# Attention decoder on eight cores: query chunks spread over the first pass, the first row maxima taken earlier, value products and sums one slot later

## The chip, the cores and the metric

One Trainium2 chip, all 8 cores. Each core computes 512 of the 4096 output rows; nothing is exchanged between cores. The time of a run is the device time of the slowest core, in microseconds (us). Engines in the rows: PE is TensorE's matrix multiply (PEld its weight load), DVE is VectorE, ACT is ScalarE, POOL is GpSimd, and SP is the engine that does nothing but start DMAs (SPq is its queue).

## What is computed

A decoder layer on `x` (4 x 1024 x 512) with a context of the same shape, 16 heads of 32 columns:

```
x = x + L0_attn(layernorm(x))          # linear attention, softmax of q by row, of k by column
x = x + L0_xattn(layernorm(x), ctx)    # causal attention on the context
x = x + L0_ffn(layernorm(x))           # int4-quantized weight plus a low-rank part
# the middle one, where the change lies:
qp = (q @ wq.T).reshape(-1, H, S, HD)
kp = (k @ wk.T).reshape(-1, H, S, HD)
vp = (v @ wv.T).reshape(-1, H, S, HD)
scores = where(causal, qp @ kp.T * scale, -1e9)
out = (softmax(scores) @ vp).reshape(-1, S, E) @ wo.T
```

The reshape does not split the columns into heads: a head is 64 consecutive rows of 512 columns, read as 1024 positions of 32 columns (16 positions a row). A core has 8 such heads.

## The kernel before, in words

Each engine has its own program, written out by hand (`block.sync`, `block.gpsimd`, `block.vector`, `block.scalar`, `block.tensor`), and they meet only at semaphores: an engine that waits holds up everything behind the wait in its own program. The change alters the order inside four of these programs (POOL's stays), and what some waits ask for.

**Before the causal attention.** The linear attention, and the products with the context, fill the first 140 us. Queries of the causal attention are made in two halves of 256 rows: `queries(half, two, i, chunks)`; one chunk is one call of `mm3`, three matmuls of 128x256 (float32 is carried as a high and a low part). The second half, 16 chunks, is not needed until the third pair of rows and is made in between the first scores: the table `PARTS` says how many chunks follow which unit. `q_high` (ACT) and `q_low` (DVE) copy it from PSUM bank 7 (`two` = 0) and bank 6 (`two` = 1) to `qres`; `store_q(2)` and `store_q(3)` (SP, L345) write it to DRAM, four DMAs of 256 KB. `load_chunks` (L357) reads queries and keys back in another layout.

**Pairs, halves, units and slots.** The 512 rows are taken as four pairs of heads (`PAIRS`, 128 rows each); a half of a pair is one head, and has eight units (`U` = 8, `NU` = 16 units a pair) of 8 rows, 128 positions. A unit has two passes. The first pass makes scores with queries on the partitions (`first_pass`, PE L1495, mask L1501), and DVE reduces them to the row maximum (L780). When a half has its eight maxima, `maxima(p, hd)` turns them: PE transposes (L1580) into PSUM (`misc`, bank 7), ACT copies the high part (L1140), DVE the low part (`nm_low`, L785), SP writes both to DRAM (L395, `nmd<-nmt`) and reads them back as two more rows of the query operand (L398, `qs<-nmd`). The second pass (`second_pass`, PE L1521, mask L1527) needs these rows (`nm_ld`), makes transposed scores with the maximum subtracted, and ACT takes exp into one of eight buffers `pt` (`unit`, L1128). PE multiplies by the values two units at a time (`values`, L1546); POOL adds the eight `pt` of a half into `total` (L518 for the first two, L525 for the other six), and PE sums `total` over the partitions (`sums`, L1566). ACT copies product and sum out (`values_out`, L1175); DVE inverts (four reciprocals, `invert`, L790) and normalizes; ACT and DVE split into high and low; PE multiplies with `wo` (`output`), DVE adds to the residual (L843) and takes the statistics of the last layernorm (L550 to L555), POOL their root (L448).

In the loop (`turn(p, more)`) a slot k (10 to 25 in each turn, `FIRST` = 10) holds on PE the second pass of one unit and the first pass of the unit one pair further on. Slot 8 and slot 16 begin a new half. In front of the loop stand the 16 units of the first pass of pair 0 alone, with the query chunks in between, and then ten slots.

```
LAG = 2
def value_units(slot):
    return (slot - LAG - 1, slot - LAG) if slot % 2 == 1 and slot > LAG else ()
PARTS = {3: 1, 4: 2, 5: 2, 6: 2, 7: 2, 8: 1, 9: 1, 10: 1, 11: 2, 12: 2}
```

**Memory.** The `pt` buffers lie over what the earlier phases used: `pt` 0 and 1 over the keys (`kres`), 2 and 3 over the queries (`qres`), 4 over the values (`vals`). So ACT waits, before unit 2 of the first half, until the queries have landed in DRAM (L1249), and before unit 4 for the values.

Of the kernel before, what the change touches and what calls it, by code (L numbers as in the profile page):

```python
# [42 lines left out]
def decoder(nc, x, cxT, Wq, Wk, WvT, Wo, bo, wqT, wkT, wvT, woT, w, bias, aT, b, ident_in, masks_in, out):  # L43
# [16 lines left out]
    LAG = 2  # L60
# [24 lines left out]
    with ctx:  # L85
# [20 lines left out]
        def over(*users):  # L106
# [8 lines left out]
            if (rest := size - (used[ctx] - before)) > 0:  # L115
# [14 lines left out]
        hn, (kres, qres, vals), pt = over(  # L130
            lambda at: pair("hn", [P, T, D], at),
            lambda at: ([pair(f"kres{i}", [P, OWN], at) for i in range(2)], pair("qres", [P, C, HALF], at),
                        sb("vals", [P, 2, D], F32, at)),
# [42 lines left out]
        misc = ps[:, 7, :]  # L176
        den_last = ps[:, 0, 0:C * R].rearrange("p (c r) -> p c r", c=C)
# [116 lines left out]
        def _(sp):  # L294
# [253 lines left out]
        def _(v):  # L548
# [234 lines left out]
            def nm_low(p, hd):  # L783
                v.wait_ge(nm_hi, 2 * p + (hd + 1))
                v.tensor_tensor(nmt[hd][:, 1, :], misc[0:U, 0:P], nmt[hd][:, 0, :], ALU.subtract).then_inc(nm_lo, 1)  # L785
# [78 lines left out]
            def turn(p, more):  # L864
                for slot in range(FIRST, FIRST + NU):
# [9 lines left out]
                    if U + 3 <= slot < U + 3 + C - 1 and more > 0:  # L875
                        invert(p, 0, slot - (U + 3))
                    if slot == NU and more > 0:
                        invert(p, 0, C - 1)
                        normalize(p, 0)
                        if p > 0:  # L880
                            output(p - 1)
                    if slot == NU + 1 and more > 0 and p > 0:
                        last_stats(p - 1)
# [10 lines left out]
                    if NU + 3 <= slot < NU + 3 + C - 1 and more > 0:  # L894
                        invert(p, 1, slot - (NU + 3))
                    if slot == NU + U and more > 0:
                        if p > 0:
                            turn_low(T + TQ + p - 1)
                        invert(p, 1, C - 1)
# [3 lines left out]
                    if more == 0:  # L903

                        if slot == U + 3:
                            for c in range(C):
                                invert(p, 0, c)
                        if slot == U + 4:
                            output(p - 1)
                            last_stats(p - 1)  # L910
                            normalize(p, 0)
                        if slot == U + 7:
                            low(p, 0)
                    if more == 0:

                        if slot == U + 5:
# [7 lines left out]
            for k in range(NU):  # L924
# [803 lines left out]
```

## Time and profile before

| | us |
|---|---|
| median of three timed runs | 276.32 (275.62 to 276.37) |
| the profiled execution | 275.49 |
| its span, on core 2, the slowest of eight | 271.9 |
| spans of the eight cores | 266.2 to 271.9 |
| PE busy | 253.0 (93%) |
| DVE busy | 165.8 (61%) |
| ACT busy | 139.5 (51%) |
| POOL busy | 118.3 (44%) |

The span runs from the first to the last instruction of a core; the rest of the profiled execution's time, 3.6 us, lies around it. The granted clock in the rows (PEclk) is 1.00 for TensorE's 2.4 GHz and 0.50 for 1.2 GHz. A row of the timeline gives start and length in us, engine, line and operation, and in brackets how long the engine had been idle and whom it waited for; an L-number is a line of the kernel before.

### The profile page before, as it was taken

How to read it: one execution, taken by the hardware profiler on the slowest of the kernel's cores; microseconds unless marked ns; L12 is line 12 of the kernel's file. 1: busy time of each engine (PE TensorE's matmuls, PEld its weight loads, DVE VectorE, ACT ScalarE, POOL GpSimd, SP SyncE). 2: the span in 40 equal slices, each digit the busy share in tenths (PEclk: the TensorE clock that was granted, in tenths of full speed). 3: DMA queues.
4: the chain of work that ended last, by engine and by line, in shares of the span. 5: the costliest groups of instructions: out<-in, count | busy, mean ns of one | idle time of the engine just before them, and what ended most of it. 6: DMA issues, size and time to landing. Idle time of an engine off the chain costs nothing.

```text
span 271.9 us, 4774 instructions; the slowest of 8 cores (266.2 to 271.9 us)
## 1 busy us (share of the span) xinstructions
PE 253.0 (93%) x1828; PEld 190.5 (70%) x1828; DVE 165.8 (61%) x310; ACT 139.5 (51%) x227; POOL 118.3 (44%) x94
## 2 busy tenths in 40 slices
PE   1999999999999999999999769999999979998995
PEld 1787878877888757879887656665666646665774
DVE  2469974852455523372468734687778945994763
ACT  3489985074111721124044933687957943775420
POOL 1466686803200240013305319688893977420320
PEclk9999999999999999999999956999999959999999
DMA  6999900404310373204979453950820000001012
GB/s 159 295 329 216 308 10 2 154 13 141 108 48 0 83 130 137 77 0 154 206 174 193 90 158 70 206 117 10 152 41 2 2 4 4 1 5 40 2 39 77
DMA packets 36470, 26.91 MB, mean 99 GB/s; under 512 B 12096, under 2 KB 28096, under 8 KB 36448
## 3 DMA queue, kind: packets, MB, share of 16 engines
q1 hardware_dynamic: 35584, 26.22, 37.4%
q10 hardware_dynamic: 864, 0.39, 0.9%
q8 instruction: 14, 0.23, 0.4%
q14 instruction: 8, 0.07, 0.1%
HBM read 19.99 MB, written 5.83 MB: 95 GB/s over the span
## 4 chain that ended last, share of the span: by engine, by line
PE 57%; DMA 10%; POOL 8%; ACT 7%; DVE 7%; SPq 5%; issue 4%; POOLq 0%; ACTq 0%; DVEq 0%
PE psum L31 10%; PE psum L33 10%; PE psum L32 9%; PE psum L1521 7%; POOL total L525 5%; PE psum L1546 5%; PE psum L1277 4%; PE psum L1495 3%; PE psum L39 3%; DMA raw<-in_L_xattn_wv_dram 2%; DMA vd<-vals 2%; SPq L290 2%; DMA qs<-nmd 2%; POOL total L518 2%; PE psum L1417 2%
## 5 line engine op out<-in xcount | busy, mean ns | idle before, releaser
L780 DVE TENSOR_REDUCE mx<-psum 128x1 f32<-128x128 f32 (+3 forms) x64 | 47.0, 748 | 26.9 <-PE psum L1501 26.2
L1128 ACT ACTIVATE pt<-psum 128x1024 f32<-128x1024 f32 (+3 forms) x64 | 41.2, 652 | 29.3 <-PE psum L1527 28.6
L525 POOL TENSOR_TENSOR total<-total,pt 128x768 f32<-128x768 f32 (+5 forms) x36 | 41.4, 1149 | 8.4 <-ACT pt L1128 3.8
L1521 PE MATMUL psum<-qs,kg 98*128 98x512 f32 (+4 forms) x96 | 34.9, 424 | 3.5 <-DMA qs<-nmd 3.2
L448 POOL TENSOR_TENSOR rstd<-mv,power 128x1 f32<-128x1 f32 x16 | 10.9, 680 | 56.1 <-DVE mv L555 56.1
L1495 PE MATMUL psum<-ks,qg 96*128 96x384 f32 (+4 forms) x96 | 29.5, 364 | 0.5 <-DVE mx L780 0.5
L1521 PEld LDWEIGHTS psum<-qs,kg 98*128 98x128 f32 x96 | 17.5, 209 | 12.8 <-issue 8.6
L1546 PE MATMUL psum<-pt,vt 128*32 128x32 f32 (+7 forms) x512 | 24.6, 307 | 0.0
L1495 PEld LDWEIGHTS psum<-ks,qg 96*128 96x128 f32 x96 | 18.2, 206 | 2.0 <-DVE mx L780 0.8
L518 POOL TENSOR_TENSOR total<-pt 128x896 f32<-128x896 f32 x6 | 12.6, 2105 | 13.4 <-ACT pt L1128 13.4
L465 POOL TENSOR_TENSOR wk_lo<-raw,wk_hi 128x2048 fp32r<-128x2048 f32 x2 | 9.2, 4615 | 18.8 <-ACT wk_hi L957 12.2
L1148 ACT ACTIVATE kg<-ks 96x512 fp32r<-96x512 f32 x16 | 17.0, 1084 | 0.0
L1501 PE MATMUL psum<-mask,identb 128*128 128x64 bf16 (+1 forms) x96 | 15.6, 217 | 0.0
L1546 PEld LDWEIGHTS psum<-pt,vt 128*32 128x32 f32 x512 | 12.3, 112 | 4.5 <-issue 0.9
L1501 PEld LDWEIGHTS psum<-mask,identb 128*128 128x128 bf16 x96 | 7.2, 103 | 11.3 <-issue 9.1
L1527 PE MATMUL psum<-mask,identb 128*128 128x64 bf16 (+1 forms) x96 | 14.9, 212 | 0.0
L790 DVE RECIPROCAL avd<-avd 128x64 f32<-128x64 f32 x28 | 14.7, 534 | 0.1
L1062 ACT ACTIVATE hT_hi<-psum 128x512 fp32r<-128x512 f32 x8 | 4.7, 598 | 17.2 <-PE psum L39 17.2
L697 DVE TENSOR_TENSOR hT_lo<-psum,hT_hi 128x512 fp32r<-128x512 f32 x8 | 5.5, 691 | 12.4 <-ACT hT_hi L1062 12.3
L31 PE MATMUL psum<-hT_hi,hn_hi 128*128 128x512 f32 x32 | 13.0, 408 | 0.0
L31 PE MATMUL psum<-hT_hi,wk_hi 128*128 128x512 f32 x32 | 12.7, 398 | 0.0
L33 PE MATMUL psum<-hT_hi,hn_lo 128*128 128x512 f32 x32 | 12.6, 392 | 0.0
(175 smaller groups left out, 652.1 us busy)
## 6 DMA issues: line engine op xcount, KB each, us to landing
ks<-qk SPq DMA_DIRECT2D x12, 256.0 KB, 6.4
qs<-qk SPq DMA_DIRECT2D x9, 256.0 KB, 4.3
raw<-in_L_attn_Wv_dram SPq DMA_DIRECT2D x4, 256.0 KB, 6.2
raw<-in_L_attn_Wo_dram SPq DMA_DIRECT2D x4, 256.0 KB, 7.0
xt<-in_x_dram SPq DMA_DIRECT2D x4, 256.0 KB, 7.9
ek<-in_L_attn_Wq_dram SPq DMA_DIRECT2D x1, 1024.0 KB, 10.6
xo<-in_x_dram SPq DMA_DIRECT2D x4, 256.0 KB, 11.0
ek<-in_L_attn_Wk_dram SPq DMA_DIRECT2D x1, 1024.0 KB, 14.5
```

Of the source, the lines that this page charges most:

```text
L31: pe.matmul(out, lh, rh, start=first, stop=False)
L32: pe.matmul(out, lh, rl, start=False, stop=False)
L33: return pe.matmul(out, ll, rh, start=False, stop=last)
L518: pool.tensor_tensor(total[hd][:, :, 8:R], probs(k - 1)[:, :, 8:R], probs(k), ALU.add).then_inc(s_two, 1)
L525: pool.tensor_tensor(out_, out_, probs(k), ALU.add).then_inc(s_add, 1)
L780: v.tensor_reduce(mx[:, k:k + 1], scores(k), mybir.AxisListType.XY, ALU.max, negate=True).then_inc(g_max, 1)
L1128: act.activation(probs(k), shifted(k), ACT.Exp, scale=SCALE).then_inc(t_exp, 1)
L1148: act.activation(out_, in_.bitcast(F32), ACT.Copy).then_inc(done, 1)
L1495: pe.matmul(out_[:, cs, :], qg[0:K, k, :], ks[p][0:K, cs, R * hd:R * hd + w_], start=True, stop=False)
L1501: last = pe.matmul(out_[:, cs, w_ - 8:w_], identb[:, :], mask[0][:, cs, :], start=False, stop=True)
L1521: pe.matmul(out_[:, cs, :], kg[0:K + 2, k, :], qs[p][0:K + 2, cs, R * hd + at:R * (hd + 1)], start=True, stop=False)
L1546: last = pe.matmul(av[HD * q:HD * (q + 1), :, at:R], vt[p][:, k, :], rhs[:, :, q, :], start=(at == 0), stop=(k % U == U - 1), skip_group_c ...
```

## The change

What it does:

- **Chunks.** `PARTS` becomes `{3: 1, 4: 1, 5: 1, 6: 2, 7: 2, 8: 1, 9: 1, 10: 1, 11: 1, 12: 1, 13: 1, 14: 2, 15: 1}`: the same 16 chunks, spread to the last unit of the first pass. `q_low(1, 0)` moves from unit 8 to unit 11, and `q_low(1, 1)` from unit 13 to behind unit 1 of the next pair's first pass; `q_high` moves accordingly on ACT, and two gathers of keys and one of queries move in between the exps. That all queries are there (`qp_lo` 4) is now asked by the first `values`, not by the first `second_pass`.
- **First maxima.** `maxima(0, 0)` is transposed into PSUM bank 5 (`first_misc`) and no longer waits for `q_low(1, 0)`. SP sends it before it waits for the values' stores, and before `load_v(0)`. SP starts the high part of all maxima once ACT has it, and waits for the low part only ahead of its own DMA.
- **Memory.** `vals` now lies under `pt` 2, a gap under 3 to 5, and `qres` under 6 and 7: ACT waits for the values' stores before unit 2, and for the queries' stores before unit 6.
- **One slot later.** `LAG` is 3, and value products run at even slots, always at the slot's end; `sums` and `values_out` go from slots 10 and 18 to 11 and 19; in the last turn `output`, `invert`, `normalize`, statistics and `last_norm` follow. The reciprocals of a half go from slots 11, 12, 13 and 16 (one each) to 12, 13 and 16 (one, one, two), `output` on DVE ahead of the last two, and the normalization from slot 16 to 17.

The diff, cut:

```diff
-    LAG = 2
+    LAG = 3
...
-            lambda at: ([pair(f"kres{i}", [P, OWN], at) for i in range(2)], pair("qres", [P, C, HALF], at),
-                        sb("vals", [P, 2, D], F32, at)),
+            lambda at: ([pair(f"kres{i}", [P, OWN], at) for i in range(2)], sb("vals", [P, 2, D], F32, at),
+                        sb("pt_gap", [P, 3, HEADS * R], F32, at), pair("qres", [P, C, HALF], at)),
...
+        first_misc = ps[:, 5, :]
...
             def maxima(p, hd):
-                sp.wait_ge(nm_lo, 2 * p + (hd + 1))
+                sp.wait_ge(nm_hi, 2 * p + (hd + 1))
                 if p > 0:
                     sp.wait_ge(nm_ld[hd], 16 * p)
                 for hl in range(2):
+                    if hl == 1:
+                        sp.wait_ge(nm_lo, 2 * p + (hd + 1))
                     sp.dma_start(nmd[hd, hl].rearrange("c u r -> u c r"), nmt[hd][:, hl, :].bitcast(F32)
...
+            maxima(0, 0)
             for t in range(TQ):
                 sp.wait_ge(st_v[t], 16)
             load_v(0)
-            maxima(0, 0)
             store_q(2)
             store_q(3)
             maxima(0, 1)
...
-                if k == U:
-                    q_low(1, 0)
                 if k == U + 1:
                     nm_low(0, 0)
-                if k == U + 5:
-                    q_low(1, 1)
+                if k == U + 3:
+                    q_low(1, 0)
             for k in range(FIRST):
                 first_pass(1, k)
+                if k == 1:
+                    q_low(1, 1)
...
             for k in range(FIRST):
                 if k == 2:
+                    for t in range(TQ):
+                        act.wait_ge(st_v[t], 16)
+                if k == 6:
                     for p in range(2, PAIRS):
                         act.wait_ge(st_q[p], 32)
+                unit(0, k)
+                if k == 0:
+                    q_high(1, 1)
...
-                return (slot - LAG - 1, slot - LAG) if slot % 2 == 1 and slot > LAG else ()
+                return (slot - LAG - 1, slot - LAG) if slot % 2 == 0 and slot > LAG else ()
...
             def maxima(p, hd):
                 pe.wait_ge(g_max, p * NU + U * (hd + 1))
                 if p == 0 and hd == 0:
-                    pe.wait_ge(qp_lo, C - 1)
+                    pe.wait_ge(vp_out, TQ)
...
-                    if slot == U + 2 or slot == NU + 2 and more > 0:
+                    if slot == U + 3 or slot == NU + 3 and more > 0:
                         sums(p, slot // U - 1)
...
-            PARTS = {3: 1, 4: 2, 5: 2, 6: 2, 7: 2, 8: 1, 9: 1, 10: 1, 11: 2, 12: 2}
+            PARTS = {3: 1, 4: 1, 5: 1, 6: 2, 7: 2, 8: 1, 9: 1, 10: 1, 11: 1, 12: 1, 13: 1, 14: 2, 15: 1}
```

SP's program, from the last values' stores to the loads for the third pair, before (the number after a name is its pair or buffer; the lines of the changed kernel are up to 7 higher: L395 is L398, L398 is L401, L407 is L410):

```order
L350 DMA vd<-vals 128x512 x2
L407 DMA vt0<-vd 128x16x32
L395 DMA nmd<-nmt0 8x16x8 x2
L398 DMA qs0<-nmd 2x16x64
L345 DMA qk<-qres_hi 128x4x128
L345 DMA qk<-qres_lo 128x4x128
L345 DMA qk<-qres_hi 128x4x128
L345 DMA qk<-qres_lo 128x4x128
L395 DMA nmd<-nmt1 8x16x8 x2
L398 DMA qs0<-nmd 2x16x64
```

and with the change:

```order
L351 DMA vd<-vals 128x512 x2
L398 DMA nmd<-nmt0 8x16x8 x2
L401 DMA qs0<-nmd 2x16x64
L410 DMA vt0<-vd 128x16x32
L346 DMA qk<-qres_hi 128x4x128
L346 DMA qk<-qres_lo 128x4x128
L346 DMA qk<-qres_hi 128x4x128
L346 DMA qk<-qres_lo 128x4x128
L398 DMA nmd<-nmt1 8x16x8 x2
L401 DMA qs0<-nmd 2x16x64
```

The first maxima stand ahead of the values' load; the four stores of queries still stand ahead of the second maxima (`nmt1`), and their data is now ready later.

PE's program in the turn of pair 1, at the sums of pair 2's first half (slots 9 and 10 of the next turn), before:

```order
L1546 MATMUL psum<-pt6,vt2 32x4x16 x4
L1546 MATMUL psum<-pt7,vt2 32x4x8 x4
L1521 MATMUL psum<-qs2,kg 128x8x56 x2
L1495 MATMUL psum<-ks3,qg 128x16x16
L1501 MATMUL psum<-mask0,identb 128x16x8
L1527 MATMUL psum<-mask1,identb 128x8x8 x2
L1580 MATMUL psum<-ident,mx 8x128
L1566 MATMUL psum<-total0,ones 32x256 x4
L1521 MATMUL psum<-qs2,kg 128x8x48 x2
L1495 MATMUL psum<-ks3,qg 128x16x24
L1501 MATMUL psum<-mask0,identb 128x16x8
L1527 MATMUL psum<-mask1,identb 128x8x8 x2
```

and with the change:

```order
L1526 MATMUL psum<-qs2,kg 128x8x56 x2
L1501 MATMUL psum<-ks3,qg 128x16x16
L1507 MATMUL psum<-mask0,identb 128x16x8
L1532 MATMUL psum<-mask1,identb 128x8x8 x2
L1587 MATMUL psum<-ident,mx 8x128
L1526 MATMUL psum<-qs2,kg 128x8x48 x2
L1501 MATMUL psum<-ks3,qg 128x16x24
L1507 MATMUL psum<-mask0,identb 128x16x8
L1532 MATMUL psum<-mask1,identb 128x8x8 x2
L1551 MATMUL psum<-pt6,vt2 32x4x16 x4
L1551 MATMUL psum<-pt7,vt2 32x4x8 x4
L1571 MATMUL psum<-total0,ones 32x256 x4
```

The sums (`total0`) now stand behind slot 10's two passes, and the last value products of the half directly ahead of them.

## Rows read from the trace of the kernel before

**Rows 1.** The head of the profile's page: span and spans of all cores.

```profile
span 271.9 us, 4774 instructions; the slowest of 8 cores (266.2 to 271.9 us)
```

**Rows 2.** Timeline of PE, core 2: start us, length us, what, [idle before <-whom].

```profile
158.41 1.19 PE L1521 MATMUL psum<-qs,kg 98*128 98x512 f32 x2 [2.95 <-DMA qs<-nmd]
...
171.04 0.49 PE L1521 MATMUL psum<-qs,kg 98*128 98x512 f32 x1
```

**Rows 3.** Timeline of SP's queue, core 2, around the first three maxima.

```profile
151.93 2.50 SPq L395 DMA_DIRECT2D nmd<-nmt  x2
155.87 0.69 SPq L398 DMA_DIRECT2D qs<-nmd  x1
...
163.42 0.66 SPq L395 DMA_DIRECT2D nmd<-nmt  x2
165.21 0.62 SPq L398 DMA_DIRECT2D qs<-nmd  x1
...
177.23 0.61 SPq L398 DMA_DIRECT2D qs<-nmd  x1
```

**Rows 4.** Timeline of DVE, core 6, end of the first pass.

```profile
154.39 0.68 DVE L749 TENSOR_TENSOR qres_lo<-psum,qres_hi 128x512 fp32r<-128x512 f32 x1
154.99 2.41 DVE L780 TENSOR_REDUCE mx<-psum 128x1 f32<-128x896 f32 x3
```

**Rows 5.** Timeline of PE, core 6: second pass, units 0, 8 and 16.

```profile
156.22 0.70 PE L1521 MATMUL psum<-qs,kg 98*128 98x512 f32 x2 [0.88 <-DVE mx L780]
...
166.02 0.49 PE L1521 MATMUL psum<-qs,kg 98*128 98x512 f32 x1
...
176.89 0.47 PE L1521 MATMUL psum<-qs,kg 98*128 98x512 f32 x1
```

**Rows 6.** Timeline of ACT, core 6: exps of units 0 and 1, then 2.

```profile
157.16 1.98 ACT L1128 ACTIVATE pt<-psum 128x1024 f32<-128x1024 f32 x2 [0.67 <-PE psum L1527]
...
160.65 0.81 ACT L1128 ACTIVATE pt<-psum 128x768 f32<-128x768 f32 x1 [1.37 <-DMA qk<-qres_lo]
```

**Rows 7.** Timeline of SP's queue, core 6: first query store, loads of maxima.

```profile
155.10 0.40 SPq L345 DMA_DIRECT2D qk<-qres_hi  x1
...
161.71 0.62 SPq L398 DMA_DIRECT2D qs<-nmd  x1
...
174.48 0.61 SPq L398 DMA_DIRECT2D qs<-nmd  x1
```

**Rows 8.** Windows of core 2: length, busy PE, PEld, DVE, ACT, POOL, PEclk, DMA, GB/s.

```profile
158.00:162.00 4.00, 3.59 (x16) 3.00 (x16) 0.71 (x2) 1.69 (x2) 0.00 (x0) 0.50 0.83 233
222.00:226.00 4.00, 4.00 (x29) 2.18 (x28) 2.04 (x5) 1.44 (x2) 3.05 (x2) 0.54 0.03 3
```

**Rows 9.** Timeline of PE, core 2: unit 16, two waits for sums, the last turn.

```profile
181.19 0.47 PE L1521 MATMUL psum<-qs,kg 98*128 98x512 f32 x1
...
184.07 0.42 PE L1566 MATMUL psum<-total,ones 128*32 128x256 f32 x4 [0.70 <-issue]
...
219.31 1.08 PE L1566 MATMUL psum<-total,ones 128*32 128x256 f32 x8 [2.44 <-POOL total L525]
220.32 0.69 PE L1521 MATMUL psum<-qs,kg 98*128 98x384 f32 x1
...
221.70 0.62 PE L1521 MATMUL psum<-qs,kg 98*128 98x320 f32 x1
...
246.81 0.50 PE L31 MATMUL psum<-wxo_hi,oT_hi 128*128 128x512 f32 x1 [0.78 <-DVE oT_lo L839]
```

**Rows 10.** Timeline of POOL, core 2: root of the variance ahead of pair 2's first sum.

```profile
208.80 0.55 POOL L448 TENSOR_TENSOR rstd<-mv,power 128x1 f32<-128x1 f32 x1 [4.07 <-DVE mv L555]
```

**Rows 11.** Timeline of DVE, core 2, slot 16 of pair 1's turn.

```profile
205.78 0.54 DVE L790 RECIPROCAL avd<-avd 128x64 f32<-128x64 f32 x1
```

**Rows 12.** Timeline of PE, core 2: the first pass begins.

```profile
140.32 0.24 PE L1495 MATMUL psum<-ks,qg 96*128 96x128 f32 x1
```

**Rows 13.** Timeline of PE, core 0: the first pass begins.

```profile
141.47 0.24 PE L1495 MATMUL psum<-ks,qg 96*128 96x128 f32 x1
```

More of the change, by code:

```diff
@@ L874, in turn @@
                         low(p - 1, 1)
-                    if U + 3 <= slot < U + 3 + C - 1 and more > 0:
-                        invert(p, 0, slot - (U + 3))
+                    if slot in (U + 4, U + 5) and more > 0:
+                        invert(p, 0, slot - (U + 4))
                     if slot == NU and more > 0:
-                        invert(p, 0, C - 1)
+                        if p > 0:
+                            output(p - 1)
+                        invert(p, 0, 2)
+                        invert(p, 0, 3)
+                    if slot == NU + 1 and more > 0:
                         normalize(p, 0)
                         if p > 0:
-                            output(p - 1)
-                    if slot == NU + 1 and more > 0 and p > 0:
-                        last_stats(p - 1)
+                            last_stats(p - 1)
                     if slot == NU + 2 and more >= 1:
@@ L893, in turn @@
                         last_shift(p - 1)
-                    if NU + 3 <= slot < NU + 3 + C - 1 and more > 0:
-                        invert(p, 1, slot - (NU + 3))
+                    if slot in (NU + 4, NU + 5) and more > 0:
+                        invert(p, 1, slot - (NU + 4))
                     if slot == NU + U and more > 0:
@@ L898, in turn @@
                             turn_low(T + TQ + p - 1)
-                        invert(p, 1, C - 1)
+                        invert(p, 1, 2)
+                        invert(p, 1, 3)
                         normalize(p, 1)
@@ L1186, in turn @@
                 for slot in range(FIRST, FIRST + NU):
-                    if slot in (U + 2, NU + 2):
+                    if slot in (U + 3, NU + 3):
                         values_out(p, slot // U - 1)
@@ L1235, in _ @@
             high_whole([wxo[0][:, :, :]], raw1[:, :, :], ld_xo, xo_hi)
-            q_high(1, 0)
             maxima(0, 0)
@@ L1240, in _ @@
             gather_k(0, 0, 0)
+            q_high(1, 0)
             gather_k(0, 0, 1)
-            q_high(1, 1)
             gather_k(0, 1, 0)
-            gather_k(0, 1, 1)
-            gather_q(1, 1)
             for k in range(FIRST):
                 if k == 2:
+                    for t in range(TQ):
+                        act.wait_ge(st_v[t], 16)
+                if k == 6:
                     for p in range(2, PAIRS):
                         act.wait_ge(st_q[p], 32)
+                unit(0, k)
+                if k == 0:
+                    q_high(1, 1)
                 if k == 4:
-                    for t in range(TQ):
-                        act.wait_ge(st_v[t], 16)
-                unit(0, k)
+                    gather_k(0, 1, 1)
+                if k == 5:
+                    gather_q(1, 1)
                 if k == 3:
@@ L1508, in second_pass @@
                     pe.wait_ge(setup_pool, 3)
-                    pe.wait_ge(qp_lo, C)
                     pe.wait_ge(vp_out, TQ)
@@ L1538, in values @@
                     if p == 0:
-                        pe.wait_ge(vp_out, TQ)
+                        pe.wait_ge(qp_lo, C)
                 if k % U == 0:
@@ L1572, in maxima @@
                 if p == 0 and hd == 0:
-                    pe.wait_ge(qp_lo, C - 1)
+                    pe.wait_ge(vp_out, TQ)
                 elif 2 * p + hd < 5:
                     pe.wait_ge(nm_lo, 2 * p + hd)
+                    if p == 0:
+                        pe.wait_ge(qp_lo, C - 1)
                 elif hd == 1:
@@ L1609, in turn @@
                 for slot in range(FIRST, FIRST + NU):
-                    if slot == U + 2 or slot == NU + 2 and more > 0:
+                    if slot == U + 3 or slot == NU + 3 and more > 0:
                         sums(p, slot // U - 1)
-                    if slot % U == 1:
-                        for n in value_units(slot):
-                            if n // NU <= more:
-                                values(p + n // NU, n % NU)
                     if slot // NU <= more:
@@ L1622, in turn @@
                         second_mask(slot % NU)
-                    if slot % U != 1:
-                        for n in value_units(slot):
-                            if n // NU <= more:
-                                values(p + n // NU, n % NU)
+                    for n in value_units(slot):
+                        if n // NU <= more:
+                            values(p + n // NU, n % NU)
                     if slot == NU + 5 and 0 < p < PAIRS - 1:
@@ L1640, in turn @@
                         output(p - 1, slot - (U + 4))
-                    if slot in (U + 2, U + 3) and more == 0:
-                        for c in ((0, 1), (2, 3))[slot - (U + 2)]:
+                    if slot in (U + 3, U + 4) and more == 0:
+                        for c in ((0, 1), (2, 3))[slot - (U + 3)]:
                             output(p - 1, c)
```

16 lines of the change are left out of this document (7 added, 9 removed).

## The prediction

> **What bounds the kernel now.** I read the page's head first: PE is busy for 93% of the span, and the eight cores differ by 5.7 us [rows 1]. With PE this full, only its few waits and its clock can give time back. So I went to PE's timeline and looked for brackets. There are three places, all behind the first 140 us.
>
> 1. Before the second pass begins, core 2's PE is idle for 2.95 us, until the first maxima have come back from DRAM [rows 2]. SP sent them at 151.93, and they were written only when their read-back was issued at 155.87; the next maxima took 163.42 to 165.21 [rows 3]. The first ones stood behind the values' load. Core 6 got its maxima in time, and there PE waits 0.88 us for DVE's maximum of unit 14 [rows 5]. That is the floor under this place.
> 2. PE waits for POOL's sums. At 219.31 this is 2.44 us; at 184.07 it is 0.70 [rows 9].
> 3. In the last turn PE waits 0.78 us for the split that `output` needs [rows 9].
>
> Behind the two long waits the granted clock is at the lower level: 0.50 in 158 to 162, 0.54 in 222 to 226 [rows 8]. Between units 0 and 8 of the second pass core 2 needs 12.63 us [rows 2], core 6 9.80 [rows 5]. So a wait with its clock costs up to 2.8 us beyond the wait itself.
>
> **The first pass.** PE loses two query chunks ahead of unit 6, and DVE loses one `qres_lo` of 0.68 us [rows 4], which moves behind the pass. Against that, DVE now stands at `q_low(1, 0)` until ACT has finished two gathers and a copy. I net this at 1.0 us. Bounds: nothing, if DVE stands as long as it wins, and 1.7, the copy and the whole wait of 1.0 or so taken together. So the second pass begins at about 155.2 instead of 156.22 [rows 5] and 158.41 [rows 2]. The first maxima are back by then: they are issued at about 149 and have nothing but the values' store ahead.
>
> **Where this wait goes.** The four query stores are now ready only when ACT has done exp 0 and `q_high`, and DVE `q_low(1, 1)`. Exp 0 starts 0.94 us behind the second pass and takes half of 1.98 [rows 5, 6]: it ends at 157.1. The two copies take some 0.6 and 0.68, so the stores start at 158.4. On core 6 the first store was issued at 155.10, and ACT was let go by the landing at 160.65 [rows 6, 7], 5.5 us later. So they land at 163.9, which is when exp 6 may start. It is wanted there at about 163.3, so this wait is short, where core 6 had 1.37 us at exp 2.
>
> The second maxima stand behind these stores on SP, and in the queue. I let them land 0.4 us behind the stores, at 164.3; from a read-back's issue to PE's start it is 2.54 us (155.87 to 158.41 [rows 2, 3]). Unit 8 starts at 166.8. PE, at core 6's 9.80 less the wait for the landing, would be ready at about 164. **So the first wait is not gone: it moves eight units on and is as long as before, 2.8 us, and the clock behind it falls.** On core 6 unit 8 started at 166.02, on core 2 at 171.04.
>
> Right behind stand the loads for pair 2, seven DMAs, and then the third maxima. From the second read-back's issue to the third's it is 12.02 us on core 2 [rows 3] and 12.77 on core 6 [rows 7]. I take 12.4. With 2.41 from there to PE (174.48 to 176.89 [rows 5, 7]), unit 16 starts at 164.3 + 12.4 + 2.4 = 179.1. This chain of DMAs holds the start of pair 1, and hides the lower clock of the half before it. Core 2 was at 181.19 [rows 9]; core 0 begins its first pass 1.15 us later [rows 12, 13], so it is at 180.25 and becomes the slowest. **Gain at this point: 0.95 us.** The bounds for the slowest core: 2.0 with 12.02 and no start offset lost, and a loss of 1 if the small copies land 2 us behind the stores.
>
> **The pair loop.** `sums` one slot later gives POOL the time of slot 10. The waits of 0.70 us and less go; POOL itself, ACT and DVE are nearly as full as PE there, so I count 0.6 for all of them (bounds 0 and 1.2). At the long wait POOL starts late: its program has the root of the variance ahead, which came at 208.80 [rows 10]. In the changed order one more reciprocal, 0.54 [rows 11], stands before the statistics, so POOL is done 0.5 later, and PE goes on at 219.8. But it has slot 10 behind it by then, which took from 220.32 to 221.70, 1.38 us at the lower clock [rows 9]. PE still waits about 1.9 us, and I let the clock fall as before. **Gain 0.9** (bounds: 0 if DVE is 1.4 later, and 2.44 + 1.4 if the wait is gone). The 0.78 us of the last turn are covered by slot 11: **0.5**, since products pushed back come due there.
>
> **Added waits.** `values` of unit 0 asks for `qp_lo` 4 at slot 4, two us after it is there: nothing. The load of the first values goes out 1.5 us later and is wanted 5 us after that; if it were late, PE would stop at slot 4. PE, ready for unit 16 before its maxima, may meet a second fall of the clock: I add 0.7 (bounds 0 and 2.8).
>
> **The sum**, in the profiled execution: 271.9 - 0.95 - 0.6 - 0.9 - 0.5 + 0.7 = 269.65. With the 3.6 us around the span that is 273.25. The median of the timed runs lies 0.8 above the profiled execution; I add half of it: **273.6 us**.
>
> **Rivals.** (a) *The second maxima come in time.* The copy has only eight rows and may not have to pass all the stores. Unit 8 then starts at 164 and unit 16, held by the same loads, at 176.8; the clock stays. That is 2.3 + 0.7 less: 270.6. Against it: in rows 3 the first maxima took 3.9 us behind one load, and 1.8 with an empty queue. The Trainium skill ("DMA: Bandwidth & Descriptors", section "Queues, rings and completion order") says that completion is not in the order of issue of one engine, since a copy may be spread over fewer of the 16 rings than the one before it; by that the small copy could pass, and the time would be this rival's 270.6. Chance 0.12.
>
> (b) *The clock holds at the sums.* A wait of 1.9 us may be short enough. The lower clock cost about 2.6 us there, by the 2.8 of the first place: 271.0. All eight cores wait there now, and I have no row of a wait of that length without a fall. Chance 0.12.
>
> (c) *No difference.* The later statistics and the reciprocals in the densest slots of DVE eat the loop's 2.0 us, and the DMA chain holds the slowest core where it was: 275.9. For it speaks that DVE has hardly a gap there. Chance 0.13.
>
> (d) *Slower.* The small copies land 2 us later than I let them, behind the stores and the first values' load, which now go out close together. Unit 16 is then at 181.1 on core 2 and 182.2 on the slowest; PE has stood idle long at both places and begins pair 1 at the lower clock, 2.8 instead of 0.7: 273.6 + 1.9 + 2.1 = 277.6. It decides from the point where unit 16 passes 180.1 on a core that begins like core 2. Chance 0.09.
>
> **How the numbers follow.** The forecast has 0.54; its own range is 271.8 to 275.4. With (a) and (b) taken in from below and (c) from above, the range is 270.0 to 276.4; it leaves out (d) and a part of (a). A measurement of this kernel can tell 0.3% from no change, 0.8 us: faster is below 275.5, slower above 277.1. Faster: forecast, (a) and (b), 0.77 with the forecast's upper tail taken off. Same: (c) and that tail, 0.14. Slower: 0.09.
>
> **What would show it.** In the changed profile: the second pass begins at about 155.2 on core 2 with no wait for `nmd`; unit 8 waits 2 to 3 us for `qs<-nmd`, and the low clock follows it; the third read-back is issued 12 to 13 us behind the second; the waits for sums of under 1 us are gone, and one of about 1.9 is left, with the low clock behind it; the cores' spans lie closer together. Wrong would be: unit 8 starting before 165 on core 2; unit 16 bound by anything but its maxima; no wait for POOL at all; or a second pass that begins at 156 or later.

## The result and the profile after

The changed kernel takes 272.86 us (median of 19 runs, 270.87 to 290.52), the kernel before 274.63 us beside it (19 runs, 273.39 to 277.01). The ratio is 0.9936, with a 95% interval of 0.9909 to 0.9963: faster, by 1.8 us. Now and then an execution of either kernel is slow as a whole, with a lower clock on one die (290.52 is one), and all ratios here leave such executions out. The 276.32 us that the prediction starts from was the median of three runs of before; over 19 it is 1.7 us lower, so the forecast is better compared as a ratio. It was 273.6 / 276.32 = 0.990.

The head of the page, the changed kernel:

```profile
span 271.1 us, 4773 instructions; the slowest of 8 cores (266.5 to 271.1 us)
```

The slowest core's span is 0.8 us shorter than before [rows 1], and in this execution the cores lie closer together: 4.6 us apart instead of 5.7. That is not a property of the kernel. Over 16 timed executions of it the cores are 6.8 us apart in the median, those of the kernel before, in the series beside the experiments, 5.1 to 5.7. Next is PE's timeline of core 2: the second pass begins (unit 0), then units 8 and 16, and the one wait for sums that is left (start and length in us, what was done, and in brackets the idle time before it and whom it waited for).

```profile
155.84 0.63 PE L1526 MATMUL psum<-qs,kg 98*128 98x512 f32 x2
...
167.29 0.73 PE L1526 MATMUL psum<-qs,kg 98*128 98x512 f32 x2 [2.23 <-DMA qs<-nmd]
...
179.31 0.74 PE L1526 MATMUL psum<-qs,kg 98*128 98x512 f32 x2 [0.92 <-DMA qs<-nmd]
...
216.98 0.64 PE L1571 MATMUL psum<-total,ones 128*32 128x256 f32 x8 [1.53 <-issue]
```

The wait of 2.95 us ahead of unit 0 [rows 2] is gone. A wait of 2.23 stands ahead of unit 8 instead, one of 0.92 ahead of unit 16, and the wait for POOL's sums is 1.53 where it was 2.44 [rows 9]. All eight cores show the same: 2.16 to 2.76 us at unit 8, 0.3 to 1.85 at unit 16 (none on core 7), 1.53 to 1.57 at the sums. "Issue" as releaser is no mistake of the kernel: these sums still wait for POOL, whose seventh sum ends 0.1 us before.

SP's queue on core 2 shows where unit 8's wait comes from.

```profile
149.26 0.65 SPq L398 DMA_DIRECT2D nmd<-nmt  x2
151.32 0.68 SPq L401 DMA_DIRECT2D qs<-nmd  x1
...
158.98 0.39 SPq L346 DMA_DIRECT2D qk<-qres_hi  x1
...
161.72 1.26 SPq L398 DMA_DIRECT2D nmd<-nmt  x2
164.99 0.64 SPq L401 DMA_DIRECT2D qs<-nmd  x1
...
168.78 1.89 SPq L410 DMA_DIRECT2D vt<-vd  x1
171.75 4.12 SPq L398 DMA_DIRECT2D nmd<-nmt  x2
177.18 0.61 SPq L401 DMA_DIRECT2D qs<-nmd  x1
```

The first maxima are back 4.5 us earlier than in rows 3 (read-back at 151.32 for 155.87). The query stores start at 158.98, where core 6 before had them at 155.10 [rows 7], and the second maxima stand behind them: their read-back is issued 3.3 us after their store, the first one 2.1 after. For the third maxima the issue of two small stores alone takes 4.12 us. The load of values ahead of them, issued at 168.78, takes 8.8 us to land.

Last, the windows (length, busy time of PE, PEld, DVE, ACT and POOL, granted clock, share of the DMA engines, GB/s) of core 4, the slowest, right behind its waits at unit 8 and at the sums, and of core 2 behind its sums.

```profile
168.00:172.00 4.00, 3.84 (x31) 3.01 (x32) 0.72 (x2) 1.46 (x2) 1.19 (x2) 0.61 0.90 210
221.00:225.00 4.00, 4.00 (x28) 2.04 (x27) 1.98 (x3) 2.35 (x4) 3.71 (x3) 0.50 0.01 2
```

```profile
218.00:222.00 4.00, 4.00 (x38) 2.73 (x37) 2.27 (x4) 2.88 (x5) 3.71 (x3) 1.00 0.01 2
```

PE is 100% busy behind both waits for sums, at 0.50 on one core and 1.00 on the other. That is the price to look for, since no bracket shows it.

**One measure for all kernels.** Each half of a pair begins with an exponential of 128x1024 (units 0, 8, 16, ...). From one to the next is the length of a half with its waits and its clock. Medians over the eight cores of one profiled execution each, in us, worked out from ACT's timeline; the first column runs from the first pass's first matmul to unit 0's exponential:

| kernel | pass to 0 | 0 to 8 | 8 to 16 | 16 to 24 | 24 to 32 | 32 to 40 | 40 to 48 | 48 to 56 |
|---|---|---|---|---|---|---|---|---|
| before | 18.3 | 10.6 | 10.6 | 10.3 | 13.2 | 10.25 | 17.35 | 10.8 |
| changed | 16.0 | 12.0 | 12.3 | 10.5 | 12.3 | 10.5 | 16.75 | 10.9 |
| e1 | 16.4 | 11.4 | 9.9 | 10.1 | 12.3 | 10.5 | 15.3 | 10.9 |
| e2 | 18.3 | 11.6 | 9.9 | 10.1 | 12.3 | 10.5 | 15.9 | 10.9 |
| e3 | 16.0 | 11.7 | 13.4 | 10.05 | 13.4 | 10.25 | 17.2 | 10.8 |
| e4 | 16.0 | 11.8 | 12.0 | 9.8 | 12.5 | 11.1 | 12.0 | 10.9 |
| e9 | 18.3 | 10.8 | 10.2 | 10.5 | 13.0 | 10.9 | 13.0 | 10.8 |
| e12 | 16.4 | 8.9 | 10.7 | 10.0 | 12.35 | 11.1 | 12.0 | 10.9 |

The change wins 2.3 us ahead of unit 0 and gives 3.1 back by unit 16; it wins 0.9 in 24 to 32 and 0.6 in 40 to 48, and loses 0.2 to 0.3 each in 16 to 24 and in 32 to 40.

The table stops at unit 56. Behind it, the cores of the kernel before need 27.7 to 27.9 us to the end of the span. In the changed kernel three cores, the slowest among them, need 27.6 to 27.7, and the other five 28.8 to 29.2: there the last store of the output lands 2.9 to 3.3 us after its issue, where it takes 1.7 to 1.8 on the three and on all cores before. Why is open.

### The profile page after: what moved, and what is told of

Its sections match the earlier page's. It is cut to its first block, busy times and chain, and to the rows that moved or that the text cites. A ratio compares the mean times of both kernels' runs of the same rounds, so it can differ in the third digit from the quotient of the medians.

```text
span 271.1 us, 4773 instructions; the slowest of 8 cores (266.5 to 271.1 us)
## 1 busy us (share of the span) xinstructions
PE 252.5 (93%) x1828; PEld 190.2 (70%) x1828; DVE 166.7 (62%) x310; ACT 140.4 (52%) x227; POOL 119.8 (44%) x94
## 4 chain that ended last, share of the span: by engine, by line
PE 67%; ACT 9%; DVE 7%; DMA 7%; issue 3%; POOL 3%; SPq 3%; ACTq 0%; DVEq 0%
PE psum L31 13%; PE psum L33 12%; PE psum L32 12%; PE psum L1526 7%; PE psum L1551 6%; PE psum L1283 4%; PE psum L1501 4%; PE psum L39 4%; DMA raw<-in_L_xattn_wv_dram 2%; DMA nmd<-nmt 2%; DMA qs<-nmd 2%; SPq L398 2%; POOL wxo_lo L468 2%; PE psum L1423 2%; DMA raw<-in_L_attn_Wo_dram 1%
## 5 line engine op out<-in xcount | busy, mean ns | idle before, releaser
L528 POOL TENSOR_TENSOR total<-total,pt 128x768 f32<-128x768 f32 (+5 forms) x36 | 41.8, 1162 | 7.9 <-ACT pt L1131 3.1
L1526 PE MATMUL psum<-qs,kg 98*128 98x512 f32 (+4 forms) x96 | 34.1, 414 | 5.7 <-DMA qs<-nmd 4.5
L451 POOL TENSOR_TENSOR rstd<-mv,power 128x1 f32<-128x1 f32 x16 | 10.8, 676 | 56.4 <-DVE mv L558 56.4
L1526 PEld LDWEIGHTS psum<-qs,kg 98*128 98x128 f32 x96 | 16.9, 202 | 14.8 <-DMA qs<-nmd 4.8
L521 POOL TENSOR_TENSOR total<-pt 128x896 f32<-128x896 f32 x6 | 12.6, 2107 | 13.3 <-ACT pt L1131 13.3
L1551 PEld LDWEIGHTS psum<-pt,vt 128*32 128x32 f32 x512 | 12.5, 114 | 4.3 <-issue 0.5
L793 DVE RECIPROCAL avd<-avd 128x64 f32<-128x64 f32 x28 | 14.0, 527 | 0.8 <-ACT avd L1178 0.8
L700 DVE TENSOR_TENSOR hT_lo<-psum,hT_hi 128x512 fp32r<-128x512 f32 x8 | 5.5, 691 | 12.4 <-ACT hT_hi L1065 12.4
## 6 DMA issues: line engine op xcount, KB each, us to landing
xo<-in_x_dram SPq DMA_DIRECT2D x4, 256.0 KB, 10.7
```

What stands on the lines that cost most here:

```text
L528: pool.tensor_tensor(out_, out_, probs(k), ALU.add).then_inc(s_add, 1)
L1526: pe.matmul(out_[:, cs, :], kg[0:K + 2, k, :], qs[p][0:K + 2, cs, R * hd + at:R * (hd + 1)], start=True, stop=False)
L1551: last = pe.matmul(av[HD * q:HD * (q + 1), :, at:R], vt[p][:, k, :], rhs[:, :, q, :], start=(at == 0), stop=(k % U == U - 1), skip_group_c ...
```

## The experiments

Twelve kernels, each beside the kernel before, whose median was 274.4 to 275.7 us there. Where microseconds of gain are named, they are the ratio's times 274.7.

### First round: the parts, one by one

**e1: query chunks back, the rest of the change kept.**

```diff
+                if k == U:
+                    q_low(1, 0)
...
-                if k == U + 3:
-                    q_low(1, 0)
+                if k == U + 5:
+                    q_low(1, 1)
...
-                if k == 1:
-                    q_low(1, 1)
...
-            PARTS = {3: 1, 4: 1, 5: 1, 6: 2, 7: 2, 8: 1, 9: 1, 10: 1, 11: 1, 12: 1, 13: 1, 14: 2, 15: 1}
+            PARTS = {3: 1, 4: 2, 5: 2, 6: 2, 7: 2, 8: 1, 9: 1, 10: 1, 11: 2, 12: 2}
```

(ScalarE's `q_high` and gathers return to their old places too.)

> The changed kernel with the query chunks, their copies and ACT's gathers back in their places of before; early first maxima, memory layout and the loop stay as changed. Theory (the four query stores, made ready late, hold the second maxima): the stores are issued near 155.5 instead of 159, unit 8 of the second pass starts near 165.5 with under 0.5 us of wait instead of 2.2 to 2.8, and the lower clock behind it is gone; the second pass begins near 155.9. Time 0.985 of before, 1.5 to 3 us less than the changed kernel. Rival (the copies of maxima are slow by themselves): unit 8 still waits 2 us or more for them, time as the changed kernel, 0.993.

**e2: before with the pair loop's part alone** (`LAG = 3`, `sums` at slot 11, VectorE's new slots).

> The kernel before with only the loop part of the change: value products, sums, copies out and reciprocals one slot later. Theory (each part gives about half of the gain): the first wait of 1.6 to 3 us ahead of unit 0 is back, the wait for POOL is 1.5 us instead of 2.44; time 0.995 of before. Rival (the loop gives everything): 0.992 to 0.994, as the whole change. Second rival (the loop part gives nothing): 1.000.

**e3: before with the first pass's part alone** (chunks, early maxima, their order on SP, buffers).

> The kernel before with only the first-pass part of the change: chunks spread, first maxima early, memory layout. Theory: no wait ahead of unit 0, 2 to 3 us at unit 8 for the second maxima, 0.5 to 1.5 at unit 16, and 2.44 us for POOL with the lower clock on all cores; time 0.997 of before. Rival (the first pass gives everything): 0.993. Second rival (moving the wait costs as much as it saves): 1.000 or above.

**e4: the changed kernel, POOL's first sum of pairs 2 and 3 ahead of the root.**

```diff
-                    if p >= 2 and k == 1:
-                        root(T + TQ + p - 2)
                     if p < PAIRS - 1:
                         unit(p, k)
+                    if p >= 2 and k == 1:
+                        root(T + TQ + p - 2)
```

> The changed kernel with one exchange on POOL: in pairs 2 and 3 the first sum goes ahead of the root of the variance. Theory (the root, which waits for DVE's statistics, makes POOL late for the sums of pair 2): pair 2's first sum starts 1.5 to 2 us earlier against its exp, PE's wait of 1.54 us for these sums is under 0.3, and the clock no longer falls there; the half behind it takes 13.7 us on every core instead of 16.8 on most; time 0.985 of before. Rival (POOL is as late from its own work): a wait of 1 us or more is left, time 0.993.

| | us | ratio | 95% |
|---|---|---|---|
| e1 | 268.65 | 0.9764 | 0.9722 to 0.9805 |
| e2 | 271.68 | 0.9871 | 0.9831 to 0.9911 |
| e3 | 274.81 | 0.9999 | 0.9974 to 1.0025 |
| e4 | 268.88 | 0.9772 | 0.9735 to 0.9809 |

None of the four ratios is where I had expected it: e1, e2 and e4 win more, and e3, at its second rival, wins less. The loop alone (e2) wins 3.5 us, more than the whole change; the first pass's part alone (e3) wins nothing. And e1 shows that the latter is two parts in one: with the chunks back, what is left of the first pass's part and the loop together win 6.5 us, 2.9 more than the loop. So it is the moved chunks, with their copies and gathers, that cost: 4.7 us by the ratios, 4.2 by the medians. The 2.9 us belong to the early maxima together with the new order of buffers, which no run takes apart; the table puts 2.0 of them ahead of unit 0 (16.37 for 18.33), where no buffer of the second pass is yet in use. In e1's SP queue, core 4, the first query store comes 4.3 us and the second read-back 3.3 us earlier than in the changed kernel (159.32 and 165.57 there):

```profile
155.06 0.39 SPq L346 DMA_DIRECT2D qk<-qres_hi  x1
...
159.91 1.27 SPq L398 DMA_DIRECT2D nmd<-nmt  x2
162.31 0.64 SPq L401 DMA_DIRECT2D qs<-nmd  x1
```

No core of e1 waits for maxima at unit 8 or at unit 16 (core 1 waits 1.27 us for a gather), and 8 to 16 takes 9.9 us for 12.3. What the chunks' move wins ahead of unit 0 is 0.3 us (16.04 for 16.37).

e4 takes the other wait away: no core waits at these sums, 40 to 48 takes 12.0 us on all eight instead of 16.75, and 32 to 40 takes 0.6 more. ACT's timeline of core 4, e4, the exponentials of units 40 and 48:

```profile
212.07 1.88 ACT L1131 ACTIVATE pt<-psum 128x1024 f32<-128x1024 f32 x2
224.05 1.02 ACT L1131 ACTIVATE pt<-psum 128x1024 f32<-128x1024 f32 x1
```

1.55 us of wait gone, 4.75 us of time gone from that half, 4.1 with what the half before it loses: more than half of the price was not in the bracket.

### Second round: do the two losses add, what is the clock's share, and can SP's order help

**e5** is e1 with e4's exchange.

> The changed kernel with both edits: query chunks, their low parts and ScalarE's gathers where they were before (as in e1), and POOL's first sum of pairs 2 and 3 ahead of the root (as in e4). Theory, two independent losses, the wait ahead of unit 8 and the wait ahead of the sums, each with the lower clock behind it: the gains of e1 (4.2 us against the changed kernel) and e4 (4.0 us) add, 264.7 us, ratio 0.964 to the kernel before; no core shows a wait over 1 us in the pair loop and the half from unit 40 to unit 48 takes 12.0 us on all cores. Rival, the two share one cause (the clock can fall only so often, or the second wait comes back because the pairs run earlier against POOL): about 268.5 us, ratio 0.977.

**e6: TensorE busy while it waits.** The matmuls are extra work; nothing reads what they write.

```diff
+            def keep_busy(n):
+                for _ in range(n):
+                    pe.matmul(misc[64:P, P:2 * P], identb[:, 64:P], mask[0][:, :, :], start=True, stop=True, skip_group_check=True)
...
+                if k == U:
+                    keep_busy(30)
                 second_pass(0, k)
...
+                    if slot == U + 3 and p == 2:
+                        keep_busy(20)
```

> The changed kernel with extra bf16 matmuls of 128 columns into unused columns of PSUM, whose results nothing reads: 30 ahead of unit 8's second pass and 20 ahead of the sums of pair 2's first half, where TensorE waits 2.2 to 2.8 us and 1.5 us. The waits for the other engines stay what they are; TensorE is only not idle in them. Theory (the larger part of a wait's price is the 1.2 GHz clock behind it): the half with the sums takes 13.7 us on all cores, as on core 2 of the changed kernel where the clock held, instead of 15.3 to 16.8; with that 3.1 us less on the slowest core, 269.8 us, ratio 0.982, and at unit 8 the clock holds too but unit 16 then waits for its read-back, so little more comes of it. Rival (the long halves come from the engines behind and not from the clock, or the clock falls all the same): as the changed kernel, ratio 0.993.

**e7: second maxima ahead of the query stores.**

```diff
+            maxima(0, 1)
             store_q(2)
             store_q(3)
-            maxima(0, 1)
```

> The changed kernel with SP's store of the second row maxima and its read-back ahead of the four query stores. Theory (unit 8 waits because the second maxima queue behind stores that wait for late chunks): the store goes at 159.9 instead of 162.1 us on core 4, the read-back is issued near 162.3 instead of 165.6 us, unit 8 waits under 0.5 us, and the kernel is some 3.3 us faster than the changed one, 269.5 us, ratio 0.981. Rival: the query stores, 3 us later, hold up the loads of pair 2's chunks, and unit 16 waits for what unit 8 no longer does: as the changed kernel, ratio 0.993, or slower, 1.00.

| | us | ratio | 95% |
|---|---|---|---|
| e5 | 266.48 | 0.9679 | 0.9644 to 0.9715 |
| e6 | 272.37 | 0.9898 | 0.9852 to 0.9945 |
| e7 | 274.58 | 0.9966 | 0.9931 to 1.0002 |

**e5:** both waits are gone at once, none is left ahead of unit 8 or of these sums, and 40 to 48 is 12.0 on all cores. The gains do not add in full: 7.1 us against the changed kernel, by the ratios, where e1 and e4 won 4.7 and 4.5 one by one (266.48 us for the 264.7 expected). In the trace three cores now wait at unit 16: 0.83, 1.06 and, on the slowest, 2.55 us, with 13.3 from unit 8 to unit 16 there. On that core SP's issue of the third maxima's two small stores takes 6.06 us:

```profile
168.94 6.06 SPq L398 DMA_DIRECT2D nmd<-nmt  x2
```

**e6** answers for the clock. PE on core 4 ahead of unit 8, and the windows of the same core behind unit 16 and behind the sums:

```profile
164.95 1.86 PE L1512 MATMUL psum<-mask,identb 128*64 128x128 bf16 x30
167.54 0.74 PE L1530 MATMUL psum<-qs,kg 98*128 98x512 f32 x2 [0.73 <-DMA qs<-nmd]
```

```profile
179.00:183.00 4.00, 3.21 (x24) 2.48 (x25) 1.16 (x3) 1.02 (x1) 1.44 (x3) 0.50 0.88 199
...
224.00:228.00 4.00, 4.00 (x38) 2.82 (x36) 2.65 (x4) 2.79 (x4) 3.71 (x3) 1.00 0.02 6
```

At the sums the theory holds to 0.1 us: 13.72 to 13.76 us on all eight cores, where the changed kernel has 13.7 on one, 15.2 on one and 16.6 to 16.8 on six. POOL is no faster, the sums come when they came; the 3.0 us are clock alone. At unit 8 the clock holds too: in 168 to 172 it is 1.00 on all cores, in the changed kernel 0.50 to 0.76. But that is given back: PE now stands longer at unit 16 (2.83 us on core 2, 0.92 in the changed kernel), and three cores then show 14.2 to 14.6 us from 16 to 24 instead of 10 to 11. Filling one wait is of no use where the next transfer is what spaces the halves. So the total came out near the rival's (0.9898, where the theory had 0.982 and the rival 0.993), with the theory's mechanism.

**e7:** the read-back is issued at 162.06 on core 4, as expected, and unit 8 waits all the same:

```profile
168.62 0.70 PE L1526 MATMUL psum<-qs,kg 98*128 98x512 f32 x2 [2.51 <-ACT pt L1131]
```

ACT's timeline of the same core says why. The exponentials of units 6 and 7 write where the query chunks lie, so they wait for the stores, which now go out at 162.73 and not at 159.32:

```profile
167.98 0.55 ACT L1131 ACTIVATE pt<-psum 128x256 f32<-128x256 f32 x2 [2.75 <-DMA qk<-qres_lo]
```

The same two places in the changed kernel, core 4:

```profile
165.26 0.55 ACT L1131 ACTIVATE pt<-psum 128x256 f32<-128x256 f32 x2 [0.75 <-DMA qk<-qres_lo]
168.16 0.73 PE L1526 MATMUL psum<-qs,kg 98*128 98x512 f32 x2 [2.76 <-DMA qs<-nmd]
```

So unit 8 has two bounds, both set by when the query stores go out: the read-back behind them and the buffers they leave. In the changed kernel the read-back is the later one, by some 2.3 us: with e7's 0.64 us from the exponential to PE, the buffers alone would have let unit 8 begin at about 165.9 (an estimate from these rows). The exchange takes the read-back away and makes the stores 3.4 us later, and then the buffers bind. The rival's mechanism shows as well: unit 16 now waits on all eight cores, 1.1 to 3.7 us. Exchanging the order does not help; earlier stores do (e1).

### Third round: what is left

**e8:** e1 with two gathers of ScalarE where the change has them.

```diff
+                if k == 4:
+                    gather_k(0, 1, 1)
+                if k == 5:
+                    gather_q(1, 1)
```

> e1 (query chunks back where they were) with ScalarE's last two gathers where the change puts them, between the exponentials of units 4 and 5. Theory (only the lateness of the query chunks, and so of the stores of their results, costs): as e1, ratio 0.976, four query stores issued from about 155, unit 8 waits under 0.5 us. Rival (the two gathers of 1.1 us between the exponentials hold ScalarE up and with it unit 8): unit 8 waits 1 us or more and the ratio is 0.985 to 0.99.

**e9:** the kernel before with e4's exchange and nothing else.

> The kernel before with nothing but POOL's first sum of pairs 2 and 3 ahead of the root. Theory (the wait of 2.44 us ahead of the sums is POOL held up by the root, which waits 3.3 us for VectorE): the first sum starts up to 3 us earlier, the sums of that half wait under 0.3 us even one slot earlier than in the changed kernel, the clock holds and the half takes 12.8 instead of 16.2 to 17.8 us: about 271.0 us, ratio 0.983. Rival (without the slot that the change gives, some 1 us of wait is left and the clock still falls): ratio 0.990 or above.

**e10:** the changed kernel with SP's loads in another order.

```diff
-            load_v(1)
             maxima(1, 0)
+            load_v(1)
```

> The changed kernel with SP's load of pair 1's values behind the third row maxima's store and read-back. In the changed kernel the issue of the two small stores takes 3.3 to 4.7 us on SP behind 7 loads of 256 KB, and 0.64 us where it comes later. Theory (the small stores wait for room behind the loads): with one load fewer ahead they go in under 3 us, unit 16's wait of 0.3 to 1.85 us is gone on all cores, and the time is 271.5 us, ratio 0.988. Rival (the six chunk loads alone fill the queue, or the issue's length is not the queue's): unit 16 waits as long as before, ratio 0.993.

**e11:** e5 with that exchange.

> e5 (chunks back and root later) with the same exchange on SP as e10. Theory: on e5's slowest core unit 16 waited 2.55 us with the clock falling behind it (13.3 us from unit 8 to unit 16 instead of 9.9); with the wait gone on all cores 264.0 us, ratio 0.960. Rival (the wait is not the load's): as e5, ratio 0.968.

**e12:** e11 with `keep_busy(7)` ahead of the first pass's last unit and `keep_busy(14)` ahead of unit 0's second pass (into `first_misc`).

> e11 with extra bf16 matmuls of 128 columns into unused PSUM columns that nothing reads, 7 ahead of the last unit of pair 0's first pass and 14 ahead of unit 0's second pass, where TensorE waits 0.49 and 0.88 us for VectorE's maxima. In e11 the stretch from unit 0's to unit 8's exponential takes 11.1 to 11.5 us on seven cores, which show the clock at 0.50 behind these two waits, and 8.9 us on the one that does not. Theory (the 2.5 us are the clock, which falls after waits of 0.49 and 0.88 us here): 8.9 us on all eight cores, unit 8 to unit 16 then 10.7 as on that one core, and the time is 1.8 us less than e11's, 263.6 us, ratio 0.958. Rival (the clock falls with busy waits too, or the read-backs are what spaces the units): as e11, ratio 0.965.

| | us | ratio | 95% |
|---|---|---|---|
| e8 | 269.63 | 0.9822 | 0.9777 to 0.9867 |
| e9 | 271.11 | 0.9872 | 0.9837 to 0.9908 |
| e10 | 271.72 | 0.9898 | 0.9856 to 0.9940 |
| e11 | 265.39 | 0.9648 | 0.9602 to 0.9694 |
| e12 | 263.32 | 0.9584 | 0.9528 to 0.9639 |

**e8:** its interval overlaps e1's, so the time alone does not decide. The trace does: stores from 155.29 on core 0, and no wait at unit 8 on any core. The gathers did not make unit 8 late.

**e9:** two statements on POOL win as much as the loop's whole part (0.9872 and 0.9871), though less than the 0.983 expected. On core 2 of e9 POOL begins the first sum at 205.95, where before the root alone came at 208.80 [rows 10], and does the root second, without a wait for VectorE:

```profile
205.95 2.10 POOL L518 TENSOR_TENSOR total<-pt 128x896 f32<-128x896 f32 x1 [3.01 <-ACT pt L1128]
208.01 0.73 POOL L448 TENSOR_TENSOR rstd<-mv,power 128x1 f32<-128x1 f32 x1
```

Here 0.92 us of wait are left on every core (I had said under 0.3), the clock holds behind it on all, and 40 to 48 takes 13.0.

**e10:** half right. The small stores are issued in 0.63 to 1.85 us instead of 3.3 to 4.7, so it was the load ahead that held SP. But they land late still (the read-back is issued 4.0 to 6.6 us after their issue began), and unit 16 waits on four cores, 0.42 to 1.80, where it had waited on seven. Its interval overlaps the changed kernel's: inconclusive in time. **e11** against e5 likewise (0.9648 and 0.9679; I had expected 0.960), but its trace shows no wait at unit 16 on any core, and at most 10.7 us from 8 to 16.

**e12:** with 21 small matmuls, all eight cores take 8.9 us from unit 0 to unit 8 (seven took 11.1 to 11.5 in e11), and the granted clock of the whole run is at least 0.999 on every core. The windows of core 3 from 156 to 159, first e11, then e12:

```profile
156.00:159.00 3.00, 3.00 (x14) 2.40 (x15) 0.66 (x3) 1.89 (x4) 0.44 (x1) 0.50 0.80 229
```

```profile
156.00:159.00 3.00, 2.83 (x19) 1.96 (x20) 1.46 (x5) 2.87 (x5) 0.93 (x1) 1.00 0.86 241
```

e12 is 4.2% faster than before. By the ratios that is 1.8 us under e11, as expected, though the two intervals overlap; from all the other kernels it is clear. How often the clock falls behind these two waits differs from run to run, though: the same waits stand in e1 and e5, and there it stayed at 1.00 on three and on four cores, where it did on one in e11. One execution does not tell the share.

## Why the prediction was right, and where it was not

The sign of the change, its size and most of its places held: -1.8 us measured; forecast were 2.3 us less span and 2.7 us less in the time. That the size came out is luck, as the parts show.

**The first pass.** The second pass was to begin at 155.2 on core 2 with no wait for `nmd`; it began at 155.84, 0.6 late, of which 0.36 is that this core begins its first pass later (140.68 for 140.32 [rows 12]). DVE did not win what I counted: PE waits 1.15 us for a maximum at 153.49, which was not in the sum. The gain ahead of unit 0 comes with the early maxima (e1), and hardly from the chunks, to which I gave 1.0 us and which win 0.3.

**Where the wait goes.** Near in every number, forecast first and measured in brackets: stores from 158.4 (158.98), unit 8 at 166.8 (167.29), a wait of 2.8 (2.23), the lower clock behind it (0.50 to 0.76 on the eight cores in 168 to 172), 12.4 us from read-back to read-back (12.19 on core 2, 13.14 on core 4), unit 16 at 179.1 (179.31) and at 180.25 on the slowest core (180.91). The slowest was core 4 and not core 0. I had the wait behind the stores in the queue, and in the changed kernel it is there: on every core the read-back is issued 0.3 to 0.4 us after the last query store has landed. The second bound, the buffers of units 6 and 7, I had as a short wait, and it is one (0.75) until the stores come still later (e7).

**"Gain at this point: 0.95 us" is the step that failed.** I set the slowest core of one execution against the slowest to come. From the first pass to unit 16's exponential the cores before needed 37.6 to 41.8 us, with core 2 at the upper end (19.66 + 12.02 + 10.14) and a median of 39.8; after, they need 39.6 to 40.9, median 40.5. Read from the slowest core alone, that is a gain of 0.9, which is the number I had; read from the median it is a loss of 0.7. With the 0.7 us that I added for a second fall of the clock, I had this part at a net gain of 0.25. Measured alone (e3) it gains nothing, 0.9999, within 0.7 us, which by itself would not contradict 0.25. On top of the loop it costs 1.8 us (the changed kernel against e2, 0.9936 and 0.9871, intervals that barely touch): the wait mended ahead of unit 0 came back, with the lower clock, ahead of units 8 and 16. Why the part costs more with the loop than without it stays open. The second fall itself is there: four cores have PEclk at 0.57 to 0.82 in 180 to 184 and take 11.2 us from 16 to 24, the other four 9.85. That is 0.7 as a mean over the cores, but 1.4 on the slowest one, for which the sum was made.

**The loop.** The three terms made 2.0 us. The waits under 1 us: 0.85 in 24 to 32, less 0.24 in 32 to 40, so 0.6 was right. The long wait: about 1.9 forecast to be left, 1.53 to 1.57 found, and the clock fell on most cores as I had let it; on core 2 it held, which was rival (b) on one core of eight. The half won 0.6 in the median, for 0.9. The last turn: 0.5 forecast, nothing found. The wait of 0.78 [rows 9] is gone, and another of 0.40 for ACT has come: 48 to 56 takes 10.87 for 10.8, and behind unit 56 the cores whose last store lands in time need 27.6 to 27.7 us for 27.7 to 27.9. Timed alone (e2), the loop wins 3.5 us (its interval allows 2.4 to 4.6), so my 2.0 were too small; over its timed executions the median core wins 2.7 us of span, the medians of its one trace add up to about 2, and the difference stays open.

**The rivals.** (a) is out: the small copy stayed behind the stores. It took 3.3 to 3.6 us from store to read-back behind them and 1.8 to 2.0 ahead of them (e7). The Trainium skill ("DMA: Bandwidth & Descriptors", section "Queues, rings and completion order") says that completion need not follow the order of issue. The trace agrees, only not at the place where rival (a) needed it: on core 2 the third maxima are in DRAM when their read-back is issued at 177.18, and the load of values issued ahead of them lands 0.4 us later; the second maxima passed the query stores on no core. (c)'s mechanism, DVE's dense slots eating the loop's gain, is out by e2. (d) needed unit 16 at 182.2 on the slowest core; it was at 180.91.

So the sum was near because two errors of like size had opposite signs: the first pass's part costs 1.8 us where I had a net gain of 0.25, and the loop wins 3.5 for 2.0. By the ratios the account is 3.5 us won by the loop (e2), 2.9 by the early maxima and the buffers (e1 against e2), 4.7 lost by the moved chunks (e1 against the changed kernel).

In absolute time there was luck as well. I had put 3.6 and 0.4 us on top of the span; the 3.6 stand in that one execution only, and every other profiled one here has 1.75 to 1.85 us around its slowest span. The span itself I had at 269.65, and it was 271.1.

## What to carry to other kernels

Behind a wait of TensorE look at the granted clock of the next microseconds: here 1.5 us of wait cost 4.7 in its half, and the cheapest cures were two statements in another order on POOL and some twenty matmuls that nothing reads. Before work is spread "into gaps" ahead of a store, ask what needs that store landed, the queue behind it and every buffer that reuses its memory: the 0.3 us won ahead of the second pass cost 4.7 behind it. And take each term from the median core as well as from the slowest, and from more than one execution where one is to be had: which cores lose their clock changes from one to the next.

## What the hardware showed that I had not expected

- The clock falls behind short waits, and not always. After waits of 0.49 and 0.88 us, the second ending 2.2 us behind the start of the first, it was at 0.50 on seven cores of e11 and not on the eighth, and the same two waits left it at 1.00 on three cores of e1 and four of e5; after 1.5 us it fell on seven of eight in the changed kernel; after 0.92 (e9) on none. The same half takes 13.7, 15.2 or 16.8 us. With TensorE busy in the wait it fell nowhere (e6 at the sums, e12). The Trainium skill ("TensorE: Matmul & The Clock Gate", "Part 1: The HAM clock gate (the "warmup" mystery)") says that the throttled state is the default and that activity releases it; the windows of e11 and e12 agree, 0.50 with the waits idle and 1.00 with them filled.
- SP's issue of two 4 KB stores takes 0.64 us, and up to 6.06 behind seven loads of 256 KB (e5); behind six it was never over 1.91 (e10, e11). With seven ahead the issue can hold SP, and with it all that stands later in its program.
